# Layer 1's quantised feed-forward placed in two parts, and the causal masks of the key-major scores made by TensorE

**Profile.** One profiled execution on the slowest core, in us unless ns is written; L12 is line 12 of the kernel. 1 busy time (PEld: TensorE's weight loads), 2 busy tenths in 40 slices (PEclk: granted clock), 3 DMA queues, 4 the chain that ended last, 5 costly groups with the idle time before them and its releaser, 6 DMA issues.

```text
span 771.7 us, 12239 instructions
## 1 busy us (share of the span) xinstructions
PE 651.5 (84%) x4633; PEld 377.2 (49%) x4633; DVE 561.2 (73%) x888; ACT 443.1 (57%) x719; POOL 316.7 (41%) x224
## 2 busy tenths in 40 slices
PE   3549999998799869999997898866786799999885
PEld 2236677675544436767665444433454433434232
DVE  5898999995264488999995258785899667777311
ACT  3838899895212349999995223433112266767573
POOL 5445666562012176666660224420455222222231
PEclk9869999999899989999999799977798789999789
DMA  6400000000000000000000000344000000000000
GB/s 196 125 1 1 1 1 1 2 1 2 0 1 0 0 1 1 2 2 1 2 1 1 2 0 1 82 122 123 1 0 1 3 1 4 2 4 2 31 14 15
DMA packets 17189, 14.50 MB, mean 19 GB/s; under 512 B 6210, under 2 KB 15212, under 8 KB 17132
## 3 DMA queue, kind: packets, MB, share of 16 engines
q1 hardware_dynamic: 17132, 13.73, 6.3%
HBM read 6.19 MB, written 1.05 MB: 9 GB/s over the span
## 4 chain that ended last, share of the span: by engine, by line
PE 38%; DVE 10%; issue 6%; ACT 4%; SPq 2%; DMA 1%; POOL 1%; ACTq 0%; DVEq 0%; POOLq 0%
PE pE L1408 5%; PE pB L1388 3%; PE pC L1278 3%; DVE nm L991 2%; SPq L325 2%; ACT arena L646 2%; PE pB L1234 2%; PE pE L1317 2%; PE pC L1199 2%; PE pA L1373 1%; PE pA L1210 1%; PE pE L1203 1%; PE pB L1288 1%; PE pE L1259 1%; PE pA L1302 1%
## 5 line engine op out<-in xcount | busy, mean ns | idle before, releaser
L374 POOL TENSOR_TENSOR arena<-arena 128x512 f32<-128x512 f32 x64 | 85.3, 1353 | 116.5 <-DVE arena L898 60.1
L383 POOL TENSOR_TENSOR rn<-ss,mhalf 128x16 f32<-128x16 f32 x32 | 104.7, 3273 | 14.5 <-DVE ss L862 11.5
L646 ACT ACTIVATE arena<-pB 128x512 f32<-128x512 f32 x132 | 63.1, 525 | 31.9 <-PE pB L1388 31.0
L991 DVE TENSOR_REDUCE nm<-pA 128x2 f32<-128x1024 f32 (+2 forms) x82 | 65.2, 816 | 19.1 <-PE pA L1377 18.1
L1278 PEld LDWEIGHTS pC<-arena 128*128 128x128 f32 x512 | 60.3, 192 | 16.4 <-ACT arena L530 16.2
L1278 PE MATMUL pC<-arena 128*128 128x128 f32 x512 | 65.5, 281 | 2.1 <-ACT arena L530 2.0
L1234 PE MATMUL pB<-identf,arena 128*128 128x128 f32 x256 | 38.1, 296 | 23.7 <-DVE arena L898 22.9
L1408 PE MATMUL pE<-arena 128*9 128x256 f32 (+2 forms) x640 | 51.2, 399 | 8.1 <-ACT xs L614 6.6
L526 ACT ACTIVATE arena<-pB 64x512 f32<-64x512 f32 x64 | 37.9, 592 | 31.6 <-PE pB L1234 31.0
L429 POOL TENSOR_SCALAR_AFFINE_SELECT arena<-arena 128x256 f32<-128x256 f32 x32 | 13.0, 407 | 96.7 <-ACT arena L646 71.4
L507 ACT ACTIVATE arena<-pC,b1e_sb 128x512 f32<-128x512 f32 (+1 forms) x24 | 16.4, 683 | 63.1 <-PE pC L1199 63.1
(11 more groups left out here) (231 smaller groups left out, 1529.7 us busy)
## 6 DMA issues: line engine op xcount, KB each, us to landing
arena<-arena SPq DMA_DIRECT2D x48, 128.0 KB, 2.4
arena<-wqkv SPq DMA_DIRECT2D x2, 768.0 KB, 5.4
x_tok<-x SPq DMA_DIRECT2D x4, 256.0 KB, 4.0
out<-lru_out SPq DMA_DIRECT2D x4, 256.0 KB, 2.3
arena<-w SPq DMA_DIRECT2D x2, 341.0 KB
rope_sb<-rope SPq DMA_DIRECT2D x1, 512.0 KB, 4.3
arena<-wo SPq DMA_DIRECT2D x2, 256.0 KB
arena<-nmT SPq DMA_DIRECT2D x24, 8.0 KB
```

The costliest lines, as they stand in the source:

```text
L374: pool.tensor_tensor(ropeA[:, v].rearrange("p (h d) -> p h d", h=HEADS), raw[:, g % 2, v].rearrange("p (h d) -> p h d", h=HEADS), table[:, ...
L383: pool.tensor_tensor(rn[:, g % 2, :], ss[:, g % 2, :], mhalf[:, :], ALU.pow).then_inc(s("rn_done"), 1)
L646: act.activation(slot[:, a, lo:hi], pB[:, a, 0:hi - lo], ACT.Exp).then_inc(s("e_done"), 1)
L991: dve.tensor_reduce(nm[:, b % 2, qt, 2 * r:2 * r + 2], max_pair(k, p)[:, :, lo:hi], AX.X, ALU.max, negate=True).then_inc(s("m_done"), 1)
```

**Starting point.**

| | before |
|---|---|
| median of 3 runs | 771.87 us |
| the profiled execution's own time | 773.41 us |
| span of its trace | 771.7 us |
| mean granted TensorE clock | 0.925 |
| busy: TensorE, VectorE, ScalarE, GpSimd | 651.5, 561.2, 443.1, 316.7 us |

**Task.**

```python
def _L1_attn_ref(x, q_w, k_w, v_w, o_w):            # x is (4, 512, 128), 16 heads of 8
    q, k, v = (split_heads(x @ w.T) for w in (q_w, k_w, v_w))
    scores = jnp.einsum('bhtc,bhkc->bhtk', q, k) * head_size ** -0.5
    scores = jnp.where(causal, scores, -jnp.inf)
    attn = jax.nn.softmax(scores, axis=-1)
    ...
def fp4_linear(x, w):                               # blocks of 16: scale = amax / 6, round to the grid
    return jnp.einsum('bsk,nk->bsn', fp4_quant_dequant(x), fp4_quant_dequant(w))
gate = fp4_linear(x, w_gate)                        # (4, 512, 352)
y = fp4_linear(x, w_up)
h = jax.nn.silu(gate) * y
ffn = fp4_linear(h, w_down)
xn = _layernorm(x)
out = x + _L1_attn_ref(xn, ...) + ffn(xn, ...)
```

**Patch.** In steps 0 to 7 only the gate and up products, silu and their product are left; these use PSUM pairs C and E, so that the maxima alternate between pairs A and B. Quantisation moves to steps 8 to 23, one unit in two steps, and transposition, down product and addition to steps 11 to 27, one tile a step. The transposed tile is put into free columns of bank pair B beside the last key-major scores, and the down product into free columns of the pair of maxima. All eight units have buffers of their own, where the attention's packed parts stood. GpSimd's two selections of each pair of heads are gone; a product with the mask matrix is added to each of the four diagonal blocks of each head (eight small products a step). The split of the maxima into three bf16 parts moves from VectorE to GpSimd, the slots of the exponentials go from six to five, and the copy of the transposed maxima goes to the step after. The diff, cut to its core:

```diff
--- before.py
+++ after.py
-PT_SLOTS = 6
-PT_LOW = 4
-PT_WIDTH = 12 * P
+PT_SLOTS = 5
+PT_WIDTH = 10 * P
-ROOMY = UNITS + 1
-PT_AT = (0, 512, 1024, 896)
+QUANT_AT = UNITS
+TILE_AT = QUANT_AT + 3
+PT_AT = (0, 640, 1024, 512)
...
+        q_hid = [arena[:, PART_AT + u // 2 * 1536 + u % 2 * UNIT:PART_AT + u // 2 * 1536 + (u % 2 + 1) * UNIT] for u in range(UNITS)]
+        cur[0] = PART_AT + BATCH * 1536
+        sg = take(UNIT).rearrange("p (s n) -> p s n", s=2)
+        c_hid = take(UNIT)
+        hqT = take(6 * P).rearrange("p (s k t) -> p s k t", s=2, k=3)
+        pT1 = take(PT_SLOTS * 2 * PT_WIDTH).rearrange("p (s a n) -> p s a n", s=PT_SLOTS, a=2)
...
-            return (q_tok[:, b % 2, :], c_tok) if kind == "tokens" else (q_hid[b % 4], c_hid)
+            return (q_tok[:, b % 2, :], c_tok) if kind == "tokens" else (q_hid[b], c_hid)
         def max_pair(k, p):
-            return (pA, pC)[(3 * k + p) % 2] if k >= ROOMY else pA
+            return (pA, pC if k >= UNITS else pB)[(3 * k + p) % 2]
...
@@ -411,26 +409,36 @@
                         at = WORK + (b - 2) * half
                         pool.memset(arena[:, at:at + half], 0.0).then_inc(s("packs_set"), 1)
-            for u in range(UNITS):
+            def quantised_hidden(u):
                 quantize("hidden", u)
                 n = QUANTS.index(("hidden", u))
-                blocks = q_hid[u % 4].rearrange("p (k c) -> p k c", c=QB)
+                blocks = q_hid[u].rearrange("p (k c) -> p k c", c=QB)
                 pool.wait_ge(s("q_sub"), n + 1)
                 pool.tensor_tensor(blocks, blocks, qsc[:, n % 2, 0:UNIT // QB].unsqueeze(2).broadcast_to([P, UNIT // QB, QB]),
                                    ALU.mult).then_inc(s("q_out"), 1)
-            zero = pool.to_reg(0.0)
+            def maxima_in_parts(b):
+                pool.wait_ge(s("m_done"), 32 * (b + 1))
+                if b >= 1:
+                    pool.wait_ge(s("nmT_ps"), b)
+                src = nm[:, b % 2, :, :]
+                pool.tensor_copy(nm_parts[:, :, 0, :], src).then_inc(s("nm_h"), 1)
...
+            maxima_in_parts(0)
             for e in range(PAIRS1):
-                slot = pT1[e % PT_SLOTS].rearrange("p a (k c) -> p (a k) c", c=P)
-                pool.wait_ge(s("e_done"), 6 * e + 4)
-                v = slot[:, 7:20:12, :]
-                pool.affine_select(v, v, [[0, 2], [1, P]], ALU.is_ge, zero, base=0, channel_multiplier=-1).then_inc(s("e_masked"), 1)
-                pool.wait_ge(s("e_done"), 6 * e + 6)
-                v = slot[:, 0:24:4, :]
-                pool.affine_select(v, v, [[0, 6], [1, P]], ALU.is_ge, zero, base=0, channel_multiplier=-1).then_inc(s("e_masked"), 1)
+                if e % 2 == 0 and e // 2 < UNITS:
+                    quantised_hidden(e // 2)
+                if e % 8 == 6 and e // 8 + 1 < BATCH:
+                    maxima_in_parts(e // 8 + 1)
         @block.scalar
         def _(act):
...
                     act.activation(nmT[:, b % 2, :], nmT_bank, ACT.Copy).then_inc(s("nmT_done"), 1)
+            def hidden_copied(t, a):
+                if a == 0:
+                    if t >= 2:
+                        act.wait_ge(s("down_ps"), t - 1)
+                    act.activation(hqT[:, t % 2, 0:2, :].rearrange("p k t -> p (k t)"), pB[:, 0, 256:512], ACT.Copy)
+                else:
+                    act.activation(hqT[0:96, t % 2, 2, :], pB[0:96, 1, 256:384], ACT.Copy).then_inc(s("hqT_done"), 1)
             def exponentials_causal(e):
-                slot = pT1[e % PT_SLOTS]
-                if e == PT_LOW:
-                    for b in range(BATCH):
-                        act.wait_ge(s(f"packed{b}"), PACKED)
+                slot = pT1[:, e % PT_SLOTS, :, :]
                 if e >= PT_SLOTS:
                     act.wait_ge(s("pv_ps"), (e - PT_SLOTS) // 2 + 1)
+                t = e + LAG - TILE_AT
                 for p, (lo, hi) in enumerate(PHASES):
                     if e >= TAIL:
                         act.wait_ge(s("e_ps"), 6 * e + 2 * p + 2)
...
@@ -643,6 +650,8 @@
                         act.activation(slot[:, :, lo:hi], src, ACT.Exp).then_inc(s("e_done"), 2)
                     for a in range(2) if e < TAIL else ():
                         act.wait_ge(s("e_ps"), 6 * e + 2 * p + a + 1)
+                        if p == 2 and 0 <= t < TILES:
+                            hidden_copied(t, a)
                         act.activation(slot[:, a, lo:hi], pB[:, a, 0:hi - lo], ACT.Exp).then_inc(s("e_done"), 1)
                     if p < 2:
                         yield p
...
                 e = k - LAG
                 probs = 0 <= e < PAIRS1
-                for i in range(2):
-                    if k < UNITS:
-                        t = 2 * k + i
-                        act.wait_ge(s("gu_ps"), t + 1)
-                        if t >= 2:
-                            act.wait_ge(s("up_mul"), t - 1)
-                        act.activation(sg[:, i, :], (pC, pB)[i][:, 0, 0:I1], ACT.Silu).then_inc(s("silu_done"), 1)
-                    if 3 <= k < UNITS + 3 and not (probs and i == 1):
-                        hidden_copied(k, i)
-                if e == 1:
-                    act.wait_ge(s("q_out"), len(QUANTS))
-                if e == 2:
-                    act.wait_ge(s("down_added"), UNITS)
+                for i in range(2) if k < UNITS else ():
+                    t = 2 * k + i
+                    act.wait_ge(s("gu_ps"), t + 1)
+                    if t >= 2:
+                        act.wait_ge(s("up_mul"), t - 1)
+                    act.activation(sg[:, i, :], (pC, pE)[i][:, 0, 0:I1], ACT.Silu).then_inc(s("silu_done"), 1)
+                drain_maxima(k)
                 drain_values(e)
                 for p in exponentials_causal(e) if probs else ():
-                    if p == 0 and 3 <= k < UNITS + 3:
@@ -979,50 +979,46 @@
                         quant_b("weights", 0)
+            def hidden_values(t):
+                u = t // 2
+                dve.wait_ge(s(f"packed{u // 2}"), PACKED)
+                dve.wait_ge(s("silu_done"), t + 1)
+                dve.tensor_tensor(q_hid[u][:, (t % 2) * I1:(t % 2 + 1) * I1], (pC, pE)[t % 2][:, 1, 0:I1],
+                                  sg[:, t % 2, :], ALU.mult).then_inc(s("up_mul"), 1)
+            def quantise(k, third):
+                u, late = divmod(k - QUANT_AT, 2)
+                if 0 <= u < UNITS:
+                    if third == 0 and not late:
+                        dve.wait_ge(s("up_mul"), 2 * u + 2)
+                    for j in ((0,), (1, 2, 3), ())[third] if not late else ((4,), (5,), (6,))[third]:
+                        quant_step("hidden", u, q_hid[u], j)
             for k in range(STEPS):
-                if 1 <= k <= UNITS:
-                    dve.wait_ge(s("up_mul"), 2 * k)
                 if k < PAIRS1:
                     b, r = divmod(k, 8)
+                    if r == 0 and b >= 2:
+                        dve.wait_ge(s("nm_l"), b - 1)
                     for i, (p, qt, lo, hi) in enumerate(((0, 3, 0, 512), (1, 2, 0, 384), (1, 0, 384, 512), (2, 1, 0, 256))):
                         dve.wait_ge(s("m_ps"), 3 * k + p + 1)
                         dve.tensor_reduce(nm[:, b % 2, qt, 2 * r:2 * r + 2], max_pair(k, p)[:, :, lo:hi], AX.X, ALU.max,
                                           negate=True).then_inc(s("m_done"), 1)
-                        for j in ((0, 1), (), (2, 3, 4), (5, 6))[i] if 1 <= k <= UNITS else ():
-                            quant_step("hidden", k - 1, q_hid[(k - 1) % 4], j)
-                        if i == 0 and 4 <= k < UNITS + 4:
-                            u = k - 4
-                            dve.wait_ge(s("down_ps"), 2 * u + 2)
-                            if k == 9:
-                                dve.wait_ge(s("nmT_done"), 1)
-                            v = x_tok[:, 2 * u:2 * u + 2, :].rearrange("p t d -> p (t d)")
-                            dve.tensor_tensor(v, pE[:, 1, 256:512], v, ALU.add).then_inc(s("down_added"), 1)
-                    if r == 7:
...
-                for t in (2 * k, 2 * k + 1) if k < UNITS else ():
-                    if k >= 4:
-                        dve.wait_ge(s("hqT_ps"), t - 7)
-                    dve.wait_ge(s("silu_done"), t + 1)
-                    dve.tensor_tensor(q_hid[k % 4][:, (t % 2) * I1:(t % 2 + 1) * I1], (pC, pB)[t % 2][:, 1, 0:I1],
-                                      sg[:, t % 2, :], ALU.mult).then_inc(s("up_mul"), 1)
-                if k == UNITS + 3:
-                    dve.wait_ge(s("hqT_done"), TILES)
+                        t = k - TILE_AT - 1
+                        if p == 2 and 0 <= t < TILES:
+                            dve.wait_ge(s("down_ps"), t + 1)
+                            dve.tensor_tensor(x_tok[:, t, :], max_pair(k, p)[:, 0, 256:384], x_tok[:, t, :],
+                                              ALU.add).then_inc(s("down_added"), 1)
+                        if i != 1:
+                            quantise(k, p)
```

(127 more changed lines are left out.)

**Forecast.** VectorE was taken to bound the early steps, TensorE the later ones. Early steps -25 us, sixteen later steps +35, their slack -6, six other steps +5 gave +9 us: 780 us, range 762 to 797 us.

**Effect.** Run time went up by 8.4%.

| | before | after |
|---|---|---|
| median | 771.33 us (4 runs, 767.8 to 771.95) | 835.69 us (4 runs, 833.74 to 836.24) |
| ratio | | 1.084, 95% interval 1.0802 to 1.0878 |
| span of the trace | 771.7 us | 833.9 us |
| mean granted TensorE clock | 0.925 | 0.908 |
| busy: TensorE, VectorE, ScalarE, GpSimd | 651.5, 561.2, 443.1, 316.7 us | 738.3, 553.2, 447.0, 284.3 us |

The account below looks back on a forecast made before the run.

Parts of the forecast that it names:

- The direction: Whole kernel: slower, at a chance of 0.67, against 0.27 for faster and 0.06 for no change.
- the price of the mask products: Key-major scores on TensorE: eight mask products a step, up to 0.14 us each, add 0.5 to 1.1 us a step.
- the masks take that back: Very end of the kernel: dropping the latency of GpSimd's selections gains 1 us, and the masks cost it again.
- Early steps: First ten steps, relieved of quantisation and down product: 5.3 us a step in place of 8.2, some 25 us less.
- The waits expected on top of VectorE's 4.3 us: Early steps: waits bring a step to 5.3 us, with VectorE's work at 4.3 us and TensorE's at about 4.6.
- VectorE's 4.3 us: Early steps: VectorE keeps maxima of about 3.3 us and two products of 0.52 us, 4.3 us a step.
- Later steps: Sixteen steps that TensorE fills already: from 4.7 to about 6.9 us each, 35 us more, less some 6 us.
- The transposition and the down product: Later steps on TensorE, per tile: about 1.0 us for the down product, an estimated 0.6 us for the transposition.
- the 6 us of slack: First of the sixteen later steps: they have slack today, which takes some 6 us off the 35 us added.
- GpSimd's selections: Off the path except at the very end, where their latency is worth 1 us.

**Why the prediction was wrong.**

The prediction was 780 us within 762 to 797, and slower as likeliest; the kernel takes 835.69 us. The direction was right, the size far off.

**The main cause.** The change loses its time through the 128-row mask products that TensorE makes in place of GpSimd's zeros. They contract over all 128 rows of the array and stand between key-major products that use 64 rows each, one head on the upper and one on the lower half. With the feed-forward moved but the masks left to GpSimd, the kernel takes 761.45 us, 9 us faster than before; with the masks as well, 835.69 us. So the masks cost 74 us. Added alone to the kernel before, they raise it from 770.52 to between 852.22 and 862.93 us. It is the rows and not the products that cost: with each mask product cut to the 64 rows of its own head's half (which leaves out half of each mask), same count, columns and order, the kernel takes 760.41 us, with 0.2 us left of their cost in a step at full clock; with all products whole but both heads' products put ahead of both masks, 787.71 us.

**The step that failed: the price of the mask products.** The prediction put eight of them a step, at up to 0.14 us each, at 0.5 to 1.1 us. The price came from mask products that stand together among their like. Between 64-row products they add 2.1 us a step: 6.5 us against 4.4 us for a step without feed-forward at full clock. For the first key tile, both heads' products took 0.23 us start to start before, and with their masks 0.96 us; with 64-row masks 0.29 us. The old trace showed the side-by-side run of the two heads, and the prediction did not ask what a product over all rows would do to it. It even held a part of the price, in the query-major scores, where 128-row masks follow both heads' products of 512 columns:

```profile
661.12 0.39 PE L1373 MATMUL pA<-arena 64*128 64x512 bf16 x2
661.44 0.29 PE L1377 MATMUL pA<-mask_sb,identb 128*128 128x128 bf16 x2
```

The next product starts at 661.65 us, so two products and their two masks take 0.32 + 0.21 = 0.53 us there, against 0.23 us for the two products ahead of other 64-row ones; with four key tiles a step that makes an estimate of 1.2 us a step, even with both masks standing together (measured in that order: 5.8 us a step against 4.4). Alternating, each head's product pays its own 0.32 us. The Trainium skill, in TensorEngine Tiling (Array Packing), Key Properties, states that "changing tiling mode (not just tile) drains the TensorE"; the trace agrees, with 0.32 us from a product of 512 columns to its mask and 0.16 us from the mask to the next product, against 0.11 us between two masks in a row. What exactly is waited for stays open: a 128-row mask's weights begin to load only as the mask itself starts (679.07 us for a mask at 679.08, both products first), those of a 64-row mask already during the product ahead (675.50 us for a mask at 675.71), and no run separates the emptying of the array from the late load.

**The clock was not in the sum.** In the changed kernel the granted clock falls at about 570 us, where steps 8 and 9 leave TensorE partly idle (busy 14.61 of 20 us), and stays at 0.50, 1.2 GHz, until about 640 us although TensorE is then busy all the time. Steps 10 to 16 take 72.2 us; at the 7.9 us of a step at full clock they would take 55 at most, so about 17 us are lost there. With the feed-forward moved and the masks left to GpSimd (the move alone) the clock falls in the same place but is back at 1.00 by 600 us, and the same seven steps take 43.9 us, 2 us more than seven times 6.0. So about 15 of the 74 us are the clock's in these steps. The long stretch at half clock thus goes with 128-row masks that alternate with 64-row products. Why the clock stays down under a filled engine was not found.

**The tail: "the masks take that back", a change of nothing.** The last stage, from step 31 on, grew from 57.2 to 76.3 us, and is 55.7 us with the move alone. Ten more steps of key-major products are still to come there. At full clock one takes 4.7 us (three in 14.1 us from 777.10 us on), against 3.1 us with the move alone (five in 15.7 us from 727.49 us on), so some 16 of the 20.6 us are the masks' cost again. The rest goes with deeper dips of the clock: its mean is 0.67 from 770 to 780 us and 0.69 from 790 to 800 us, where with the move alone the two lowest stretches of 10 us there have 0.78 and 0.88.

**Early steps: mis-sized on the good side.** Predicted were 5.3 us a step in place of 8.2, which over ten steps is 29 us and was entered as 25; measured are 4.0 us in most of the steps, 4.5 us on average, and 38.0 us saved. The waits expected on top of VectorE's 4.3 us mostly did not come (VectorE is busy 19.16 of 20 us). That fits the alternating pairs of maxima, which let TensorE run ahead, but no run takes these alone. The 4.3 us was itself a little high: two maxima in a row, 0.95 and 0.41 us, take 1.29 us together.

**Later steps, without the masks: right in the step, a little low in the sum.** The transposition and the down product were put at 1.6 us a step; with the move alone a step at full clock goes from 4.4 to 6.0 us. Sixteen of them less the 6 us of slack would be 20 us; steps 10 to 30 grew by 27.5 us, from 101.9 to 129.4, with the dips of the clock and with waits, 2.4 us of them for the split of the maxima that GpSimd now makes. The move alone comes to -9 us in all. GpSimd's selections were indeed nearly off the path: before, none of TensorE's waits between 529 and 714 us is put down to them, and with the move alone its weight loads wait 1.1 us for them from 576 to 706 us. In the last stage the weight loads wait 6.7 us for them before and 8.6 us with the move alone, yet that stage takes 55.7 us with the selections and 56.9 us with 64-row masks in their place.

**What to carry to other kernels.**

Price an added product by its neighbours, not by its columns: look in the trace at the distance between starts where it will stand, and see whether those around it share the array by halves. A product over all rows put between half-height ones ends their overlap; group such products, or give them the rows of their neighbours. Do not take work from an engine with slack to give it to the one that bounds the stage because its products look short; and when a change has two parts, measure each alone, since here a gain of 9 us was hidden under a loss of 74.

**What the runs showed of the hardware.**

- Products of 64 rows on the two halves of the array overlap almost wholly: two of 512 columns occupy 0.23 us between starts, and with two 64-row masks of 128 columns behind them 0.29 us. With 128-row masks between them the four take 0.96 us, and with the masks behind both 0.54 us.
- The half clock can outlast a filled TensorE: it stayed at 0.50 for about 70 us in the changed kernel with TensorE busy 20.00 of 20 us in each window from 580 us on, and for about 50 us with the masks alone, but came back within some 20 to 35 us in the kernels with the feed-forward moved and no 128-row masks in the key-major scores, or with these masks grouped.
